# Routing sums placed at the last two score steps and after, the iotas load issued first, TensorE waits dropped where another covers them

### Which function is being tuned?

```python
# x: (8, 1024, 256), 16 heads of 16, relative positions clipped to +-64, 8 experts, 2 chosen, capacity 128
xn = layernorm(x)
rel = clip(r[:, None] - r[None, :], -64, 64) + 64
q, k, v = (proj(W) for W in (Wq, Wk, Wv))
logits = (q k^T + einsum('bhld,lmd->bhlm', q, Ek[rel]) + einsum('bhmd,lmd->bhlm', k, Eq[rel])
          + einsum('lmd,lmd->lm', Eq[rel], Ek[rel])) * hd ** -0.5
attn = softmax(logits)
out_attn = attn @ v + einsum('bhlm,lmd->bhld', attn, Ev[rel])
probs = softmax(xn @ w_router); top 2 experts of each token, first choices ranked before second ones
dispatch, combine = masks of (token, expert, slot), tokens ranked past slot 128 dropped
h = gelu(einsum('gech,ehf->gecf', xg dispatched, wi)); expert_out = h @ wo
out_moe = einsum('gech,gtec->gth', expert_out, combine)
y = x + out_attn + out_moe
```

### What does the change do?

- SUM goes from SPREAD + 4 = 117 to STEPS - 2 = 126, so the sums over `spread` take steps 126 to 133 instead of 117 to 124, and the addition at FOLD goes from step 125 to 134.
- `iotas` is loaded with the first inputs and no longer in step 0; it gets memory of its own and loses two of its tables, whose numbers `numbers_of_picks` makes from others, in step 0 instead of in `where_in_experts` (step 2).
- The first of the late projections stands ahead of the first scores, the others up to one step earlier, with the ScalarE and GpSimd work behind them.
- The memsets of `keys` for heads 4 to 7 (`ones_and_pads`) are spread over steps 6 to 9; the rows of `qa_odd` that held ones come by a DMA instead of a memset. The DMA queue's wait on `late_set` goes from step 0 to step 14.
- TensorE waits are left out or made conditional, and `near_in` has one semaphore for each half of the ring instead of one for each pair.

```diff
 RANKS_AT, WHERE_AT, SLOTS_AT, INDEX_AT, CLEAR_AT = 1, 2, 5, 6, 7
 FILL_AT = (0, 2)
 GATHER_AHEAD = 4
+PADS_AT = 6
 MOE_FROM = 18
 UP = 2
 UW = F // UP
...
 MOE_END = MOE_FROM + 2 * (len(MOE_KINDS) * E + 4)
 SPREAD = MOE_END + 7
 SUMS = 2
-SUM = SPREAD + 4
+SUM = STEPS - 2
 FOLD = SUM + TOPK * NT // SUMS
...
-IOTAS = P + 2 * TOPK * NT + 1
+IOTAS = P + 1
...
-        slot_is, iotas = over(0, ("slot_is", [P, TOPK * NT, P], BF16), ("iotas", [P, IOTAS], F32))
+        slot_is, = over(0, ("slot_is", [P, TOPK * NT, P], BF16))
...
+        iotas = sb("iotas", [P, IOTAS])
...
-        late_set, x_rows_set = sem("late_set"), sem("x_rows_set")
+        late_set, x_rows_set, ones_in = sem("late_set"), sem("x_rows_set"), sem("ones_in")
...
-        win_out, near_in = [sem(f"win_out{n}") for n in range(NR // 2)], [sem(f"near_in{n}") for n in range(NP // 2)]
+        win_out, near_in = [sem(f"win_out{n}") for n in range(NR // 2)], [sem(f"near_in{n}") for n in range(NP // QD)]
...
                             if at == 0:
                                 ge(sp, tpy_done, NT * (GH * (g - 2) + 2 * (j + 1)))
                                 if g == 1 and j == 0:
-                                    sp.wait_ge(late_set, 1)
+                                    sp.wait_ge(fold_done, NCH)
+                                    sp.dma_start(qa_odd[ROW_W:K_ALL].rearrange("k h n -> k (h n)").bitcast(U32), i["ones"]).then_inc(ones_in, 16)
                             if at < 3:
                                 load_query_slot(hd, 2, 2 * at, done)
                                 load_query_slot(hd, 2, 2 * at + 1, done)
...
                     if 0 <= at < SLOTS:
                         if at == 0:
                             ge(sp, tpy_done, NT * GH * (g - 1))
+                        if at == 0 and g == 1:
+                            sp.wait_ge(late_set, 1)
                         if at == 0 and g == 2:
                             sp.wait_ge(k_out[1], 16 * PARTS)
                         load_key_slot(GH * g, at, ka_in[g % 2])
...
                     k = n - LW
                     if k % 2 == 0 and 0 <= k < STEPS:
 
-                        ge(sp, near_in[k // 2 % (NP // 2)], 16 * (k // NP))
+                        if k % QD == 0:
+                            ge(sp, near_in[k // QD % 2], 32 * (k // NP))
                         sp.wait_ge(prob_ready, k + 2)
                         for m in (k, k + 1):
 
...
                         ge(sp, near_done, k // QD - 1)
                         sp.wait_ge(win_out[k // 2 % (NR // 2)], 32 * (k // NR + 1))
                         src = bass.AP(prow.tensor, (k % NP) * P * WIN, [[WIN + 1, P], [P * WIN, 2], [1, P]])
-                        sp.dma_start(near[:, k % NP:k % NP + 2, :], src).then_inc(near_in[k // 2 % (NP // 2)], 16)
+                        sp.dma_start(near[:, k % NP:k % NP + 2, :], src).then_inc(near_in[k // QD % 2], 16)
                     for hd in range(1, H):
                         if hd >= QL_FIRST and n == skew_store_step(hd):
                             skew_store(hd)
...
                     for part, at in ((0, 7), (1, 9), (2, 11)):
                         if n == at:
                             store_k(1, part)
-                    if n == FILL_AT[0]:
-                        sp.dma_start(iotas[:], i["iotas"]).then_inc(iotas_in, 16)
                     for k in range(TOPK):
...
+                sp.dma_start(iotas[:], i["iotas"]).then_inc(iotas_in, 16)
                 sp.dma_start(qa_even[ROW_W:K_ALL].rearrange("k h n -> k (h n)").bitcast(U32), i["ones"]).then_inc(q_in, 16)
...
                         hd, t = ql_tile(n)
                         if t == 0 and hd >= GH:
                             pe.wait_ge(qa_in[hd // GH % 2][hd % GH // 2], 16 * (SLOTS + 1) * ((hd // GH + 1) // 2))
-                        pe.wait_ge(ql_ready, ql_reads(n - 1))
-                        ge(pe, rows_ready, quads_until(n, LROWS))
-                        ge(pe, near_read, quads_until(n, LNEAR))
+                        if quad_at(n, LROWS) is None and quad_at(n, LNEAR) is None:
+                            pe.wait_ge(ql_ready, ql_reads(n - 1))
+                        if quad_at(n, LROWS) is not None:
+                            pe.wait_ge(rows_ready, quad_at(n, LROWS) + 1)
+                        if quad_at(n, LNEAR) is not None:
+                            pe.wait_ge(near_read, quad_at(n, LNEAR) + 1)
                         t_.matmul(aux[:, 0:NXT], qa_of(hd)[0:KR, t * P:(t + 1) * P], tabq[:], start=True, stop=True).then_inc(ql_done, 1)
 
                 def fold_chunk(k):
...
                 def scores(n, half):
 
                     hd, t = divmod(n, NT)
+                    if n == ST and half:
+                        pe.wait_ge(ones_in, 16)
                     if n % ST == 0 and half and hd >= GH:
                         pe.wait_ge(ka_in[hd // GH % 2], 16 * (SLOTS + 1) * ((hd // GH + 1) // 2))
                     row = slice(t * P, (t + 1) * P)
...
                     return last
 
                 def far_probs(k):
-                    pe.wait_ge(rows_ready, k // QD + 1)
+                    if k % QD == 0:
+                        pe.wait_ge(rows_ready, k // QD + 1)
                     ge(pe, tpx_read, k)
                     far(k, tpx, NT // 2, NT, 0).then_inc(tpx_done, 1)
 
                 def near_probs(k):
 
-                    pe.wait_ge(prob_ready, k + 1)
+
+                    if k + LT >= STEPS:
+                        pe.wait_ge(prob_ready, k + 1)
                     ge(pe, tpy_read, k)
                     for a in range(NEAR):
                         t_.transpose(tpy[:, a * P:(a + 1) * P], prob[:, k % NR, a * P:(a + 1) * P], ident[:])
...
                     hd = q // 2
                     if at == 0:
                         ge(pe, normed, q)
-                        pe.wait_ge(tpx_read, QD * (q + 1))
-                        pe.wait_ge(tpy_read, QD * (q + 1))
+                        if q == NQ - 1:
+                            pe.wait_ge(tpx_read, QD * (q + 1))
+                            pe.wait_ge(tpy_read, QD * (q + 1))
                     if "near" in BURSTS[at]:
-                        pe.wait_ge(near_read, q + 1)
                         pe.wait_ge(nearA_ready, q + 1)
                     for what in BURSTS[at]:
                         for c in range(QD):
...
 
                     q = quad_at(n, LROWS)
                     if q is not None:
-                        ge(pe, near_read, quads_until(n - 1, LNEAR))
-                        pe.wait_ge(ql_ready, ql_reads(n - 1))
-                        pe.wait_ge(parts_ready, q + 1)
+                        if not ql_tile(n - 1):
+                            ge(pe, near_read, quads_until(n - 1, LNEAR))
+                        if ql_tile(n - 1):
+                            pe.wait_ge(ql_ready, ql_reads(n - 1))
+
+                        if n >= STEPS:
+                            pe.wait_ge(parts_ready, q + 1)
                         for c in range(QD):
                             last = t_.matmul(aux[0:ROW_U, c * P:(c + 1) * P], mparts[:, q % 2, PARTS * c:PARTS * c + ROW_U], identb[:], start=True, stop=True)
                         last.then_inc(rows_done, 1)
                     q = quad_at(n, LNEAR)
                     if q is not None:
-                        ge(pe, rows_ready, quads_until(n - 1, LROWS))
-                        pe.wait_ge(ql_ready, ql_reads(n - 1))
-                        for k in range(QD * q, QD * (q + 1), 2):
-                            pe.wait_ge(near_in[k // 2 % (NP // 2)], 16 * (k // NP + 1))
+                        if not ql_tile(n - 1):
+                            ge(pe, rows_ready, quads_until(n - 1, LROWS))
+                        if ql_tile(n - 1):
+                            pe.wait_ge(ql_ready, ql_reads(n - 1))
+                        pe.wait_ge(near_in[q % 2], 32 * (q // 2 + 1))
                         for c in range(QD):
                             last = t_.transpose(aux[:, c * P:(c + 1) * P], near[:, (QD * q + c) % NP, :], ident[:])
                         last.then_inc(near_done, 1)
...
                         k = UP * e + j
                         if half == 0:
                             pe.wait_ge(wi_in[k % 2], 16 * (k // 2 + 1))
-                            pe.wait_ge(xinT_ready, e + 1)
+                            if j == 0 and before != "xin":
+                                pe.wait_ge(xinT_ready, e + 1)
                         mine = FT // UP // 2
                         for f in range(half * mine, (half + 1) * mine):
                             for h in range(DH):
...
                         k = 2 * e + j
                         if half == 0:
                             pe.wait_ge(wo_in[k % 2], 16 * (k // 2 + 1))
-                            pe.wait_ge(hid_ready, UP * (e + 1))
+                            if j == 0:
+                                pe.wait_ge(hid_ready, UP * (e + 1))
```

(82 more changed lines are left out.)

### What did one profiled run look like?

The page is one execution under the profiler, slowest core; times in us unless marked ns, Lnnn a source line. Parts: engine busy times, 40 slices in busy tenths (PEclk is TensorE's granted clock), DMA queues, the critical chain, the costliest instruction groups (busy, mean ns, idle before and its releaser), DMA issues.

```text
span 494.7 us, 14944 instructions; the slowest of 8 cores (483.7 to 494.7 us)
## 1 busy us (share of the span) xinstructions
PE 426.5 (86%) x5470; PEld 337.1 (68%) x5470; DVE 377.5 (76%) x891; ACT 305.9 (62%) x740; POOL 229.6 (46%) x250
## 2 busy tenths in 40 slices
PE   0999998477999989999899999999899899857785
PEld 0548894134768768788788887878788678645573
DVE  7987286587878877878877888787878877859941
ACT  1453662255766667677677677767676767844572
POOL 6100006441644646666576666666566634523221
PEclk9986887655788879999999999999999989998799
DMA  8488891846676765778779887778884745671122
GB/s 202 173 241 249 237 237 44 270 121 206 169 200 208 248 204 167 197 247 214 222 211 269 234 225 241 196 232 256 262 221 135 208 126 139 200 253 60 54 64 87
DMA packets 103470, 95.59 MB, mean 193 GB/s; under 512 B 6837, under 2 KB 90038, under 8 KB 102621
## 3 DMA queue, kind: packets, MB, share of 16 engines
q1 hardware_dynamic: 101382, 90.22, 62.5%
q0 software_dynamic: 768, 2.10, 1.6%
q10 hardware_dynamic: 1248, 2.31, 1.3%
HBM read 51.28 MB, written 43.32 MB: 191 GB/s over the span
## 4 chain that ended last, share of the span: by engine, by line
PE 56%; DVE 20%; DMA 9%; issue 5%; SPq 4%; ACT 2%; DVEq 1%; POOLq 1%; POOL 0%; ACTq 0%
PE po L723 11%; PE lg L677 8%; PE pk L780 6%; PE pk L790 5%; DVE least L1560 4%; DVE lg L1567 4%; PE tpy L700 4%; PE tpx L687 4%; PE aux L746 3%; DVE xn L1611 2%; PE lg L808 2%; DVE fold L1282 2%; DMA prow<-prob 2%; PE tpy L687 2%; DMA spread<-out_d 2%
## 5 line engine op out<-in xcount | busy, mean ns | idle before, releaser
L1182 POOL TENSOR_TENSOR bandu<-fold,consts 128x256 f32<-128x256 f32 x128 | 105.8, 828 | 148.9 <-DVE nmax L1567 144.7
L1125 ACT ACTIVATE prob<-lg,nmax 128x256 f32<-128x256 f32 x128 | 62.0, 484 | 95.8 <-DVE nmax L1567 90.0
L1567 DVE CUSTOM_DVE_ANT_0 lg<-lg,bandu,least 128x512 f32<-128x512 f32 x128 | 97.1, 759 | 25.5 <-DVE least L1560 18.3
L1115 ACT ACTIVATE probT<-tpx 128x512 f32<-128x512 f32 x128 | 77.2, 603 | 25.3 <-PE tpx L687 24.8
L1560 DVE TENSOR_REDUCE least<-lg 128x1 f32<-128x512 f32 x128 | 87.4, 683 | 0.0
L723 PE MATMUL po<-probT,vals 128*18 128x128 f32 x2048 | 73.2, 287 | 0.7 <-DVE acc L1552 0.6
L677 PE MATMUL lg<-keys,qa_even 96*128 96x128 bf16 (+7 forms) x232 | 54.4, 317 | 13.8 <-DVE least L1560 10.2
L723 PEld LDWEIGHTS po<-probT,vals 128*18 128x18 f32 x2048 | 53.3, 102 | 17.4 <-issue 15.0
L1255 DVE SCALAR_TENSOR_TENSOR tlin<-consts,aux 128x128 f32<-128x128 f32 x113 | 39.0, 350 | 32.5 <-PE aux L644 31.6
L677 PE MATMUL lg<-keys,qa_odd 96*128 96x128 bf16 (+7 forms) x232 | 50.0, 293 | 14.2 <-DVE least L1560 11.7
L700 PE MATMUL tpy<-consts,prob 128*128 128x128 f32 x256 | 52.9, 291 | 1.6 <-ACT probT L1120 1.4
(11 more groups left out here) (228 smaller groups left out, 854.2 us busy)
## 6 DMA issues: line engine op xcount, KB each, us to landing
skew<-tlin SPq DMA_DIRECT2D x32, 512.0 KB, 5.4
prow<-prob SPq DMA_DIRECT2D x96, 128.0 KB, 3.4
fq<-skew SPq DMA_DIRECT2D x16, 512.0 KB, 5.7
near<-prow SPq DMA_DIRECT2D x64, 128.0 KB, 4.3
wi<-in_wi SPq DMA_DIRECT2D x16, 512.0 KB, 6.5
xn<-in_wo SPq DMA_DIRECT2D x16, 512.0 KB, 6.2
keys_x<-opnd_x SPq DMA_DIRECT2D x12, 288.0 KB, 6.1
keys<-opnd_k SPq DMA_DIRECT2D x24, 136.0 KB, 4.3
```

What stands on the lines that cost most here:

```text
L1115: a.activation(places(NT // 2, NT), tpx[:], ACT.Exp, scale=-1.0).then_inc(tpx_read, 1)
L1125: a.activation(prob[:, n % NR], bank(near_bank(n))[:, 0:WIN], ACT.Exp, bias=nmax[:, n % NM:n % NM + 1], scale=-1.0).then_inc(prob_ready, 1)
L1182: p.tensor_tensor(bandu[:, n % NF, 0:WIN].rearrange("p (a c) -> p a c", a=2), fold[:, hd, t].rearrange("p (a c) -> p a c", a=1).to_broadca ...
L1567: v.tensor_tensor_reduce(yb, yb, bandu[:, n % NF], 1.0, found, ALU.add, ALU.min, accum_out=nmax[:, n % NM:n % NM + 1]).then_inc(max_ready, 1)
```

### How fast was the old version?

| | before |
|---|---|
| time, median of 3 | 498.19 us (498.17 to 498.62) |
| profiled execution, its own time | 496.48 us |
| span of its slowest core | 494.7 us (cores 483.7 to 494.7) |
| TensorE (PE) busy | 426.5 us, 86% |
| VectorE (DVE) busy | 377.5 us, 76% |
| ScalarE (ACT) busy | 305.9 us, 62% |
| GpSimd (POOL) busy | 229.6 us, 46% |
| chain that ended last | PE 56%, DVE 20%, DMA 9%, issue 5%, SPq 4% |

### Faster or slower?

Faster: a run takes 3.9% less time than it did.

The changed kernel takes 479.35 us (median; 479.23 to 480.21), the one before 498.37 us (498.17 to 498.62) beside it: a ratio of 0.9607, 95% interval 0.9579 to 0.9635, or 19.0 us less. The profiled execution of the changed kernel took 479.32 us, its longest span is 477.5 us (474.9 to 477.5).

What follows compares the result with a forecast made beforehand. The prediction took VectorE to be the limit at both ends of the loop and mainly TensorE's dense stream in the middle. It summed 498.2 - 11.5 (end) - 6 (start) - 1.5 (middle) = 479 us, range 473 to 486.

Steps and rivals of the forecast that it cites:

- The end: Steps 117 on: sums, wait for spread and addition leave live VectorE steps for its later idle time; net about -11.5 us.
- undisturbed pace: End of the loop: steps without expert work take 2.4 us each, so nine steps would take 21.6 instead of 35.1 us.
- sums that stay: Step 126 and later: two pairs of sums, 1.8 us, stay beside live steps; the rest meets an idle VectorE.
- What the end gave back: Emptying of the pipeline: the addition, now at step 134, may hold back the last stores by some 0.5 us.
- The start: Before and in the first steps: iotas loaded early, a projection in TensorE's idle time, pads off GpSimd's path; -6 us.
- The middle: Middle of the loop: TensorE waits left out are mostly already met or still waited for elsewhere; about -1.5 us.
- The sum: Whole kernel: 498.2 - 11.5 - 6 - 1.5 = 479 us, likeliest range 473 to 486; faster 0.96.
- The other side: Crowded sums delay last norms, start trades wait for low-clock projections; gains returned, about 499 us; within 0.2% 0.02, slower 0.02.

### Why was the prediction right, and where its terms missed?

**The main cause.** Every step of the loop passes through VectorE twice, and TensorE's next scores wait for it, so that whatever else VectorE does or waits for between two live steps is paid, but for the little that it was idle there anyway, while after the last step it has long idle stretches and does the same work nearly free. In the kernel before, steps 117 to 127 held a wait for `spread`, the experts' results, to land (4.40 us on the slowest core), eight pairs of sums and an addition of 2.03 us. With the start of the sums moved from step 117 to 126 and nothing else changed, that stretch fell from 36.0 to 23.0 us, the emptying of the pipeline behind it grew from 21.0 to 22.7 us, and all other stages stayed. By these stages that one constant is worth 11 of the 19 us.

**The end, forecast at -11.5 us.** Right in its mechanism, and a little too large. It was added up as 13.5 us that the nine steps with sums and the wait paid above an undisturbed pace, less 1.8 us for sums that stay and 0.5 us for a late addition, which makes 11.2 us. In the changed kernel the stretch from step 117 to the end takes 46.9 us instead of 57.1 us (medians of the eight cores, each core's two stages added), -10.2 us, and 10.9 us less on the slowest cores. The forecast took the pace of undisturbed steps, 2.4 us, as what the steps would return to; at 23.4 us for ten steps, with 1.82 us of sums between two of them, they came out a little below it: (23.4 - 1.8) / 10 = 2.2 us. With the sums started at step 120 instead, where `spread` has landed, the stretch took 28.6 us: six more pairs between live steps cost 5.1 us. They made VectorE busy for 7.0 us more and took up 1.9 us of its idle time, so work there is not paid in full, but by nearly three quarters. The other 7.4 us of the kernel before are the wait (median 3.4 us of its cores), the addition (2.0 us) and an eighth pair (1.9 us); nothing is left over for the lower clock there, 0.82 instead of 1.00, as a cause of its own. Against one pair kept between live steps the forecast booked two (1.8 us); a pair took 1.82 us there, being alongside GpSimd's `nearA`, so the amount was right and the reason not.

**What the end gave back: forecast 0.5 us, measured 2.1 us.** This term was mis-sized, and the place was another. The forecast looked to the addition at step 134, ahead of the last stores. It did stretch, from 2.03 to 3.07 us, but ended at 472.11, while the matmul that the last `norm` needs ran from 472.01 to 472.45, and that `norm` began at 472.48. The loss lies earlier: the pair between the last two live steps delays the last `lg`, TensorE then idles 1.8 us for ScalarE's reads, and on most cores its clock falls behind that gap. In the kernel before, the gap at this place was 0.5 to 0.8 us, and all eight cores kept 2.4 GHz:

```profile
475.88 0.39 PE L687 MATMUL tpx<-qa_odd,keys 105*128 105x128 bf16 x4 [0.69 <-ACT probT L1115]
...
476.87 0.85 PE L723 MATMUL po<-probT,vals 128*18 128x128 f32 x24
```

The kernel with only the sums moved shows both outcomes on two cores of one execution; the core that kept 2.4 GHz:

```profile
453.46 0.39 PE L687 MATMUL tpx<-qa_odd,keys 105*128 105x128 bf16 x4 [1.80 <-ACT probT L1115]
...
454.45 0.85 PE L723 MATMUL po<-probT,vals 128*18 128x128 f32 x24
```

and one that fell to 1.2 GHz:

```profile
460.93 0.39 PE L687 MATMUL tpx<-qa_odd,keys 105*128 105x128 bf16 x4 [1.80 <-ACT probT L1115]
...
461.92 1.47 PE L723 MATMUL po<-probT,vals 128*18 128x128 f32 x24
```

The same 24 matmuls take 0.85 and 1.47 us, and the last stage of these cores takes 21.27 us at a mean clock of 0.95 and 22.91 us at 0.87. So some 1.6 us of the loss is the clock, and about 0.3 us remains, whose place is not shown. The gap alone does not decide: in the changed kernel seven of eight cores took longer than 0.85 us for these matmuls (1.09 to 1.49), with only the sums moved six of eight, but with the sums started at step 120 only two of eight, behind the same gap of 1.78 us, and there the other six emptied the pipeline in 20.8 to 21.1 us, no more than before. Why the clock falls on more cores when the sums start late stays open. The Trainium skill, "TensorE: Matmul & The Clock Gate", Part 1, states that the array runs at 2.4 GHz after activity and at 1.2 GHz after idleness, and that when it changes varies from run to run for the same kernel; these two cores, which differ within one execution of one kernel, agree with it, at 1.47 against 0.85 us behind the same 1.80 us gap.

**The start, forecast at -6 us.** Right: steps 0 to 12 fell from 47.8 to 41.5 us, -6.2 us. The forecast named three parts without sizing each. Put back, they are the load of `iotas` in step 0, held in the DMA queue behind a wait on GpSimd's memsets, 3.3 us on top of the memsets (a wait of 3.0 us comes back in the profile); the memsets of `keys` and `qa_odd` ahead of the loop, 1.8 us; and the old place of the projections, 1.3 us. The memsets cost by holding back GpSimd's later work: VectorE waited 1.87 us for the band of step 2, so that step 1 grew from 2.88 to 4.10 us, and step 2 grew from 3.10 to 4.22 us, since VectorE's `gate` ended only with GpSimd's late `qrest` (1.77 us instead of 0.66 us). That `tok` took 2.18 us beside a memset, instead of 0.70 us, lengthened no step: step 0 took 3.07 us, and 3.09 us in the changed kernel.

**The middle, forecast at -1.5 us.** This is the part that most of the changed lines are about: more than 200 waits of TensorE that another wait covers are left out. With them left out alone, and every core granted 0.92 or more, the kernel took 490.62 us (median of seven executions) where the kernel before took 492.16 us (six): 1.5 us less, as forecast. Taken without regard to the clock, the ratio is 0.9966, interval 0.9920 to 1.0011, which leaves room for no gain too. Where the 1.5 us lie is not shown, and the changed kernel does not show them in its middle: on the slowest cores the stage from step 12 to step 117 took 308.73 us before and 308.83 us after, and one profiled execution of each kernel cannot settle it, as cores of like clock differ by 3 us in that stage. The large waits of TensorE are others. Those of the changed kernel (what waited, for what, us in the whole span, times, longest):

```profile
PE lg L687 <- DVE least L1591: 10.5, 15, 2.8
PE aux L754 <- DVE tlin L1281: 6.7, 14, 0.7
```

The first was 21.9 us before, and fell with the two ends of the loop; against these, waits that are already met cost little each.

**The sum.** 479 us was forecast and 479.35 us measured, closer than its terms, which is in part luck. The profiled executions show -17.2 us (spans of 494.7 and 477.5 us), which the stages explain; the timed ones show -19.0 us, since the kernel before took 496.48 us when it was profiled and 498.37 us when it was timed. These 1.8 us are in no trace, and what they were stays open; they made up for an end that gave back 1.6 us more than forecast and for a middle stage in which the two profiled executions show no gain.

**The other side.** That the sums crowded behind step 126 would delay the last norms and return the whole gain did not come about: VectorE was still idle for 2.34 us before the norm of the last quad but one, so that norm waited for TensorE and not for the sums.

### What carries over to other kernels?

Look up, for each piece of work that no one is waiting for, whether the engine that does it is the one that the loop's own chain passes through, and whether the same engine idles later: moving such work by a constant was worth 11 us here, and taking out more than 200 met waits on the busiest engine about 1.5 us. So look first at the waits in front of which the profile shows idle time. A load should not be issued behind a wait that it does not need in an in-order DMA queue; that cost 3.3 us here. When delayed work is moved to the end, look at the first idle gap that it opens on TensorE, since behind a gap of 1.8 us most cores lost some 1.6 us to the lower clock. And compare whole times only among executions that were granted the same clock: a gain of 1.5 us was hidden in a scatter of over 7 us.

### What did the runs show of the hardware?

**Two engines beside each other.** A pair of sums, each with two operands in SBUF, took 0.88 us alone, 1.35 us beside GpSimd's `bandu` (0.78 us) and 1.82 us when GpSimd's `nearA` ran from 451.59 to 452.86; the addition took 2.03 us alone and 3.07 us beside the next `nearA`. Beside `nearA` the excess, 0.94 and 1.04 us, is most of that multiply's 1.27 us. VectorE's `gate` likewise ended within 0.04 us of GpSimd's `qrest` in the changed kernel (0.66 us) and with the memsets put back first (1.77 us, as `qrest` ran later there). The Trainium skill, "SBUF — State Buffer", Who interferes with whom, states that a VectorE instruction with two SBUF inputs contends with a GpSimd instruction that reads SBUF, and calls the port pair that they share an exclusive lock; these rows agree.

**A clock between the levels.** In the same execution of the kernel before, two cores on different dies, in the same 4 us of the prologue; the first is on the die that was 5 us later at step 0 (us, busy times of PE, PEld, DVE, ACT and POOL, then PEclk, DMA share, GB/s):

```profile
60.00:64.00 4.00, 4.00 (x62) 4.00 (x60) 3.93 (x9) 2.60 (x5) 0.00 (x0) 0.81 0.72 159
```

```profile
60.00:64.00 4.00, 4.00 (x64) 4.00 (x62) 3.46 (x14) 2.64 (x5) 0.00 (x0) 1.00 0.84 184
```

TensorE is busy throughout on both, and is granted 0.81 on one and 1.00 on the other, and so it was on all four cores of either die, none of them at 1.2 GHz; step 0 begins at 79.55 and 74.70 us. The Trainium skill, "TensorE: Matmul & The Clock Gate", Part 1, describes a peak-current limit that takes a die to 13/16 of 2.4 GHz, 1.95 GHz, once three of its cores run dense matmuls; 0.81 is that share, but the other die ran the same program at 1.00, and in the stretch from 420 to 436.8 us the first one did as well.
